# Two edge sorts on one core: swap masks in PSUM, joint predicated copies, another column layout, histograms in the first sort

### What is the reference?

```python
edge_index = jnp.stack([src, dst])
x = _layernorm(x + _L0_gnn_ref(x, edge_attr_2, src, dst, ...), axis=-1)
x = _layernorm(x + _L1_gnn_ref(x, edge_index), axis=-1)
x = _layernorm(x + _L2_gnn_ref(x, edge_index, edge_attr_16, ...), axis=-1)
x = _layernorm(x + _L3_gnn_ref(x, src, dst, L3_gnn_W, L3_gnn_b), axis=-1)
# inside a layer (0 as example): moments of z[src], z[dst]; attention per edge; sums per node
w = expv / denom[dst]
msg = w[:, None] * (z_src + ez)
return jax.ops.segment_sum(msg, dst, num_segments=N)
```

### Which lines change?

The swap mask moves from SBUF to two PSUM banks, and the transposes keep four banks where they had six. The two float words lie side by side, and one predicated copy moves a half of both; ScalarE's copies go by halves as well. Within a row, element bits are placed anew: the two highest of eleven stand lowest in the address, and in the transposed layout the block number does. The reads and writes of the transposes, the decoding and the stores follow the new order. The histograms run in the first block, between the stages of the first sort; the sizes of all computations stay.

```diff
--- before.py
+++ after.py
@@ -144,7 +144,8 @@
         table = [dram(f"table{l}", (NB * P, w)) for l, w in enumerate(TWL)]
         sums = [dram(f"sums{l}", (ROWS, w)) for l, w in enumerate(RW)]
 
-        ps = [top.enter_context(nc.psum_tensor(f"bank{i}", [P, 512], F32)) for i in range(8)]
+        banks = top.enter_context(nc.psum_tensor("banks", [P, 8 * 512], F32))
+        ps = [banks[:, i * 512:(i + 1) * 512] for i in range(8)]
 
         ident = sbt(top, "ident", [P, P])
         ones = sbt(top, "ones", [P, P])
@@ -179,8 +180,8 @@
         area = sbt(setup, "area", [P, 2 * NB * D])
         part_of = lambda at, n: area[:, at:at + n]
         key = [part_of(i * TC, TC) for i in range(2)]
-        load_e = [[part_of((2 + 2 * w + i) * TC, TC) for i in range(2)] for w in range(E2)]
-        swap = sbt(setup, "swap", [P, TC // 2], I32)
+        load_e = [part_of((2 + E2 * i) * TC, E2 * TC).rearrange("p (e c) -> p e c", e=E2) for i in range(2)]
+        swap = banks[:, 2 * 512:4 * 512].bitcast(I32)
         zeros = sbt(setup, "zeros", [P, W // 2])
 
         sorting = {}
@@ -226,53 +227,61 @@
 
         PLAN, SORTED, N_STAGES = sort_layout()
 
+        ROW_TOP = 2
+
+        def address_bit(j):
+
+
+            if in_rows(j):
+                return j - FREE + 4
+            return j + ROW_TOP if j < FREE - ROW_TOP else j - (FREE - ROW_TOP)
+
+        def way_bit(k, j):
+
+            if in_rows(j):
+                return address_bit(k) if k < LEVELS else None
+            return address_bit(k) if k < FREE else None
+
+        def in_order(a):
+
+            return a.rearrange("p (c h) -> p h c", h=1 << ROW_TOP)
+
+        def to_order(a):
+            return a.rearrange("p (h c) -> p h c", h=1 << ROW_TOP)
+
         def pairs(a, k, j):
 
...
+            c, d = address_bit(j), way_bit(k, j)
+            if d is None:
+                v = a.rearrange("p (x j l) -> p x j l", j=2, l=1 << c)
                 return [(v[:, :, 0, :], v[:, :, 1, :], True)]
...
+            if d == c + 1:
+                v = a.rearrange("p (x d j l) -> p x d j l", d=2, j=2, l=1 << c)
+                return [(v[:, :, w, 0, :], v[:, :, w, 1, :], w == 0) for w in range(2)]
+            if d > c:
+                v = a.rearrange("p (x d m j l) -> p x d m j l", d=2, j=2, l=1 << c, m=1 << (d - c - 1))
+                return [(v[:, :, w, :, 0, :], v[:, :, w, :, 1, :], w == 0) for w in range(2)]
+            v = a.rearrange("p (x j m d l) -> p x j m d l", d=2, j=2, l=1 << d, m=1 << (c - d - 1))
+            return [(v[:, :, 0, :, w, :], v[:, :, 1, :, w, :], w == 0) for w in range(2)]
 
         def swap_views(k, j):
 
...
+            c, d = address_bit(j), way_bit(k, j)
+            if d is None:
+                return [swap.rearrange("p (x l) -> p x l", l=1 << c)]
+            if d == c + 1:
+                v = swap.rearrange("p (x d l) -> p x d l", d=2, l=1 << c)
+                return [v[:, :, w, :] for w in range(2)]
+            if d > c:
+                v = swap.rearrange("p (x d m l) -> p x d m l", d=2, m=1 << (d - c - 1), l=1 << c)
+                return [v[:, :, w, :, :] for w in range(2)]
+            v = swap.rearrange("p (x m d l) -> p x m d l", d=2, m=1 << (c - d - 1), l=1 << d)
+            return [v[:, :, :, w, :] for w in range(2)]
 
         def halves(a, j):
...
+
+            v = a.rearrange("p e (x j l) -> p e x j l", j=2, l=1 << address_bit(j))
+            return [v[:, :, :, i, :] for i in range(2)]
 
         def between(n):
 
@@ -315,23 +324,17 @@
                 if loads:
                     ins_.then_inc(s["swap"], 1)
                     dve.wait_ge(s["swap"], n + 1)
-                    dve.wait_ge(s["copied"], E2 * (n + 1))
-                    low = 1 << (j - FREE if in_rows(j) else j)
-                    m = swap[:].rearrange("p (x l) -> p x l", l=low)
-                    for w in range(len(loads)):
-                        lo, hi = halves(loads[w][side_of(e, w)][:], j)
-                        to_lo, to_hi = halves(loads[w][1 - side_of(e, w)][:], j)
-                        V.copy_predicated(to_lo, m, hi)
-                        ins_ = V.copy_predicated(to_hi, m, lo)
+                    low = 1 << address_bit(j)
+                    m = swap.rearrange("p (x l) -> p x l", l=low)[:, None, :, :].to_broadcast([P, E2, TC // 2 // low, low])
+                    was, to = halves(loads[e["load_side"]], j), halves(loads[1 - e["load_side"]], j)
+                    for i in range(2):
+                        dve.wait_ge(s["copied"], 2 * n + i + 1)
+                        ins_ = V.copy_predicated(to[i], m, was[1 - i])
                 ins_.then_inc(s["stage"], 1)
                 if meanwhile:
                     for i in between(n):
                         meanwhile(i)
                 dve.wait_ge(s["stage"], e["ops"])
-
-        def side_of(e, w):
-
-            return e["load_side"]
 
         side = 0
         for e in PLAN:
@@ -355,14 +358,17 @@
                     continue
                 i, want, side, ops = e["move"]
                 pe.wait_ge(s["stage"], ops)
-                for a in [key[side]] + [t[e["load_from"]] for t in loads]:
+                words = [key[side]] + ([loads[e["load_from"]][:, w, :] for w in range(E2)] if loads else [])
+                for a in words:
                     for q in range(4):
-                        bank = ps[2 + used % 6]
-                        if used >= 6:
-                            pe.wait_ge(s["kept"], used - 5)
+                        bank = ps[4 + used % 4]
+                        if used >= 4:
+                            pe.wait_ge(s["kept"], used - 3)
                         for c in range(4):
-                            f = (4 * q + c) * P
-                            mm = PE.matmul(bank[:, c * P:(c + 1) * P], a[:, f:f + P], ident[:], start=True, stop=True,
+                            f = 4 * q + c
+                            from_ = a[:, f * P:(f + 1) * P] if want == "columns" else \
+                                a.rearrange("p (r c) -> p c r", c=TC // P)[:, f, :]
+                            mm = PE.matmul(bank[:, c * P:(c + 1) * P], from_, ident[:], start=True, stop=True,
                                            is_transpose=True, skip_group_check=True)
                         mm.then_inc(s["flipped"], 1)
                         used += 1
@@ -375,15 +381,19 @@
                 n, k, j = e["n"], e["k"], e["j"]
                 if e["move"] is not None:
                     i, want, side, ops = e["move"]
-                    for w, (a, to) in enumerate([(key[side], key[1 - side])] +
-                                                [(t[e["load_from"]], t[1 - e["load_from"]]) for t in loads]):
+                    for w, to in enumerate([key[1 - side]] + ([loads[1 - e["load_from"]][:, w, :] for w in range(E2)]
+                                                              if loads else [])):
                         for q in range(4):
                             act.wait_ge(s["flipped"], used + 1)
+                            bank = ps[4 + used % 4]
                             o_ = to[:, q * 512:(q + 1) * 512]
+                            if want == "columns":
+                                o_ = to.rearrange("p (r c) -> p c r", c=TC // P)[:, 4 * q:4 * q + 4, :]
+                                bank = bank.rearrange("p (c r) -> p c r", r=P)
                             if w == 0 and want == "rows" and k < LEVELS:
-                                ins = AC.activation(o_, ps[2 + used % 6][:], ACT.Copy, scale=sign[:, k - FREE:k - FREE + 1])
+                                ins = AC.activation(o_, bank, ACT.Copy, scale=sign[:, k - FREE:k - FREE + 1])
                             else:
-                                ins = AC.copy(o_, ps[2 + used % 6][:])
+                                ins = AC.copy(o_, bank)
                             ins.then_inc(s["kept"], 1)
                             used += 1
                 if loads:
@@ -392,8 +402,9 @@
                         act.wait_ge(s["kept"], used)
                     elif e["ops"] > 1:
                         act.wait_ge(s["stage"], e["ops"] - 1)
-                    for t in loads:
-                        AC.copy(t[1 - e["load_side"]][:], t[e["load_side"]][:]).then_inc(s["copied"], 1)
+                    was, to = halves(loads[e["load_side"]], j), halves(loads[1 - e["load_side"]], j)
+                    for i in range(2):
+                        AC.copy(to[i], was[i]).then_inc(s["copied"], 1)
 
 
         ready = {k: sem(f"ready_{k}") for k in "ds"}
@@ -466,50 +477,23 @@
             a, b = key[SORTED][:].bitcast(I32), key[1 - SORTED][:].bitcast(I32)
             link(V.tensor_scalar(b, a, 31, -2147483648, ALU.arith_shift_right, ALU.bitwise_or))
             link(V.tensor_tensor(a, a, b, ALU.bitwise_xor))
-            V.tensor_scalar(load_e[0][0][:].bitcast(I32), a, (1 << EID_BITS) - 1, None,
```

(83 more changed lines are left out.)

### What did one profiled run look like?

The page is one execution under the profiler, slowest core; times in us unless marked ns, Lnnn a source line. Parts: engine busy times, 40 slices in busy tenths (PEclk is TensorE's granted clock), DMA queues, the critical chain, the costliest instruction groups (busy, mean ns, idle before and its releaser), DMA issues. The chain is left out here.

```text
span 13013.6 us, 59233 instructions
## 1 busy us (share of the span) xinstructions
PE 2469.7 (19%) x11516; PEld 1936.9 (15%) x11516; DVE 6021.0 (46%) x14953; ACT 2182.5 (17%) x3584; POOL 8914.2 (68%) x8546
## 2 busy tenths in 40 slices
PE   0133333340000000000000002666664320000000
PEld 0122222230000000000000002555553320000000
DVE  8899899882022222231111113777775341222222
ACT  0133333310011111112222210111111000111110
POOL 0388888887677777757777766777776007777775
PEclk8555555555555555555555556888887555555555
DMA  4000000011222222212222212333332011222221
GB/s 176 18 11 11 10 10 10 10 39 13 33 54 56 56 54 56 48 41 52 53 52 53 53 39 57 86 88 86 87 86 66 4 13 38 55 54 55 55 53 40
DMA packets 709445, 627.99 MB, mean 48 GB/s; under 512 B 455376, under 2 KB 538473, under 8 KB 708211
## 3 DMA queue, kind: packets, MB, share of 16 engines
q0 software_dynamic: 273056, 240.52, 11.5%
q1 hardware_dynamic: 434320, 372.85, 9.1%
q10 hardware_dynamic: 1728, 11.11, 0.2%
HBM read 319.01 MB, written 304.83 MB: 48 GB/s over the span
## 5 line engine op out<-in xcount | busy, mean ns | idle before, releaser
L1061 POOL DMA_INDIRECT l_rows<-table,l_sources x4704 | 4444.6, 945 | 1542.8 <-issue 1433.4
L534 POOL DMA_INDIRECT e_rows<-in_rec,base x1568 | 2296.9, 1465 | 479.0 <-issue 477.5
L1061 POOL DMA_INDIRECT l_pair<-table,l_slab x1568 | 1504.4, 959 | 482.9 <-issue 470.1
L1254 DVE TENSOR_TENSOR_SCAN l_totals<-l_factor,bank 128x510 f32<-128x510 f32 (+3 forms) x672 | 752.6, 1161 | 1692.6 <-ACT bank L1407 1691.7
L1185 DVE TENSOR_TENSOR l_score<-l_rows,base 128x14 f32<-128x14 f32 x224 | 44.5, 199 | 2786.2 <-DMA l_rows<-table,l_sources 2786.2
L1370 PE MATMUL bank<-ident,l_kept 128*65 128x128 f32 (+2 forms) x4 | 1.9, 463 | 6859.1 <-DVE junk L1303 6859.1
L1417 ACT COPY l_kept<-l_totals 128x476 f32<-128x476 f32 (+3 forms) x672 | 638.8, 967 | 3301.2 <-DVE l_totals L1254 3291.4
L1370 PEld LDWEIGHTS bank<-ident,l_kept 128*65 128x65 f32 (+2 forms) x4 | 0.7, 170 | 6860.0 <-DVE junk L1303 6860.0
L680 PE MATMUL bank<-Z 125*128 125x98 bf16 x3200 | 620.9, 366 | 1369.7 <-DVE Z L663 1369.7
L396 ACT COPY area<-area 128x2048 f32<-128x2048 f32 x342 | 636.5, 1908 | 1310.7 <-DVE area L325 1228.5
L314 DVE TENSOR_TENSOR area<-area 128x512 f32<-128x512 f32 (+1 forms) x936 | 800.6, 908 | 36.7 <-ACT area L384 26.8
(11 more groups left out here) (309 smaller groups left out, 6061.2 us busy)
## 6 DMA issues: line engine op xcount, KB each, us to landing
l_rows<-table,l_sources POOLq DMA_INDIRECT x4704
sums<-l_kept SPq DMA_DIRECT2D x112, 476.0 KB, 3.0
sums<-l_kept SPq DMA_DIRECT2D x224, 231.0 KB, 3.5
sums<-l_kept SPq DMA_DIRECT2D x112, 462.0 KB, 2.6
seeds<-zeros SPq DMA_DIRECT2D x130, 392.0 KB
sums<-l_kept SPq DMA_DIRECT2D x112, 448.0 KB, 2.5
l_pair<-seeds SPq DMA_DIRECT2D x224, 224.0 KB, 3.3
e_rows<-in_rec,base POOLq DMA_INDIRECT x1568
```

The source lines that it names most:

```text
L534: GP.indirect_dma_start(e_rows[:, u, g, :], None, A["rec16"], bass.IndirectOffsetOnAxis(e_ids[:, s * G16 + g:s * G16 + g + 1], 0)).then_in ...
L1061: GP.indirect_dma_start(pair[:, u, g, 0:D] if gated else rows[:, u, g, :], None, table[l], bass.IndirectOffsetOnAxis(at, 0)).then_inc(rows ...
L1254: V.tensor_tensor_scan(flat(totals[:, s % 2, h, 0:n, :]), flat(factor[:, s % 2, 0:n, :]), flat(fresh[s % 2][h][:, 0:n, :]), 0.0, ALU.mult, ...
```

### What were the times without the change?

| what | us |
|---|---|
| median of 3 runs | 13018.68 (13015.28 to 13032.13) |
| profiled execution, time | 13015.36 |
| profiled execution, span | 13013.6 |
| first block, until its last VectorE work is stored | about 529 |
| first gather of edge records issued | 533.73 |
| last VectorE work of the second sort, L624 | 2733.85 |
| last gather of edge records issued | 3307.23 |
| store of the node table, L901 | 3311.36 |
| VectorE busy / GpSimd busy, whole span | 6021.0 / 8914.2 |

### Faster or slower?

New time over old: 0.9881, so faster.

The changed kernel takes 12868.18 us in the median of 4 runs (12864.13 to 12873.86) where the kernel before takes 13022.35 us (13015.28 to 13032.13): ratio 0.9881, interval 0.9864 to 0.9899, 154 us less.

A forecast was written before the change was run, and what follows sets the result against it. The prediction took GpSimd's gathers to bound the second stage, and VectorE the first, which gates them. +405 us before the gathers and -485 us in them gave -80 us, 12940 us, range 12875 to 13010 us.

The forecast's parts named there:

- The second stage ends with GpSimd, and VectorE's savings there do not reach the end by themselves: Second stage: 1,568 gathers take 2,776 us in all; VectorE waits 325 us, so its savings count only through the gathers.
- The histograms add 405 us to the first block: First stage, 529 us long: 200 histogram steps of 2.1 us move in, making it about 934 us.
- A copy with its mask in PSUM leaves the gathers alone, as a scan with one operand in PSUM does: Second stage: with the mask in PSUM, a predicated copy should be like the scan beside which a gather lasted 0.94 us.
- Copies and histograms together give the gathers 485 us back: Second stage: of 816 us that gathers lose beside VectorE, 485 come back, so the gathers take 2,290 us.
- 816 us lost beside VectorE: Second stage: undisturbed, 1,568 gathers with gaps take 1,960 us at 1.25 us each; the other 816 us are lost.
- 91 beside the moments: Second stage: the rest of the 816 us, after 485 and 240, was put on the moments, an estimate.
- The sum, 80 us less: Whole kernel: +405 us before the gathers and -485 us in them give -80 us, 12940 us; faster had 0.79.
- 240 us stay lost to the second sort's comparisons and minima: Second sort: 240 of the 816 us that gathers lose were put on comparisons and minima, an estimate.
- Layout and joint copies bring little by themselves: Second stage: they shorten VectorE's part to about 1,950 us, still less than the gathers, so they bring little.
- If a predicated copy holds GpSimd up wherever its mask stands, the time ends near 13320 us: Second stage: joint copies cost gathers about 400 us, only the histograms' 140 us come back; slower had 0.13.

### Why the forecast had the direction and half the size

The main cause of the 154 us: with the swap mask in PSUM the predicated copies of the second sort no longer hold up GpSimd's gathers, which end the stage. Putting the mask alone back into SBUF in the changed kernel lengthened the gathers from 2234.4 to 2599.8 us and the kernel from 12868 to 13248 us; putting it alone into PSUM in the kernel before (with four transposing banks in place of six, as in the change) shortened the gathers from 2774.4 to 2283.6 us and the kernel to 0.9736 of its time. The moved histograms worked against that: they start the gathers 402 us later and are worth 102 us to them, so that the changed kernel without that move took 12581 us.

- *The second stage ends with GpSimd, and VectorE's savings there do not reach the end by themselves.* Right. VectorE waited 325 us for the end of the stage before and 306 us after, though its second sort had shrunk from 2170 to 1647 us.
- *The histograms add 405 us to the first block.* Right: the first gather moved from 533.73 to 940.61 us, 407 us, of which 402 go with the histograms alone (in the kernel before, 403). A histogram step costs about 2.1 us of VectorE in the first sort as in the second.
- *A copy with its mask in PSUM leaves the gathers alone, as a scan with one operand in PSUM does.* Right: 0.94 us for a gather beside such a copy, 2.0 to 2.1 us beside the same copy with an SBUF mask. In the traces of the second sort, of 2,047 gathers that met a copy with its mask in PSUM (three kernels) none lasted over 1.0 us; of 1,319 that met one with its mask in SBUF (the other three) 1,073 did. A gather counts here as meeting the VectorE instruction at work 0.11 us after it began. The Trainium skill, "SBUF — State Buffer", section "Who interferes with whom", says that a VectorE instruction with two SBUF inputs contends with a GpSimd instruction that reads SBUF, and one with at most one SBUF input, outside certain fast modes, does not; the two runs that moved the mask alone agree. The same page of the Trainium skill, section "SBUF: two separate sides", says that whichever of the two starts first gets the shared pair of ports for its whole instruction and the other waits; no run here shows VectorE held: its 128x1024 minimum took 1218 ns in the first sort, with no gather beside it, and 1219 ns in the second.
- *Copies and histograms together give the gathers 485 us back.* This is the term that was mis-sized: it measured 540.0 us. Of the 816 us lost beside VectorE (814 by the measured gaps) the forecast left 331 lost, 240 beside the second sort's comparisons and minima and 91 beside the moments; 274 us stayed lost, 201 in the second sort and 73 outside of it. The split was further off. About 140 us of the 485 were meant for the histograms, the rest, about 345 us, for the copies. In the changed kernel the mask's place is worth 365 us, in the kernel before 491 us; the histograms are worth 102 us with masks in PSUM and 284 us with masks in SBUF. The step that failed is the sharing-out itself: the 816 lost microseconds were handed to VectorE's operations in shares that add up, and they don't. That the sum came within 55 us of the measured one is in part luck: the layout and the joint copies, which it put at nothing, took 53 to 110 us away again. One order of the edits that was run through is 284 us for the histograms, minus 110 us for layout and joint copies, plus 365 us for the mask, together 540; in the other order it is 491 us for the mask, minus 53 us for layout and joint copies, plus 102 us for the histograms, again 540.
- *The sum, 80 us less.* The two profiled spans differ by 151 us. Of the 71 us between, 55 are the term just named, 5 the shorter way from the last gather to the layers, and 13 fall in the layers and are not put down to the change; the later begin, 407 us and not 405, takes 2 off. The 7 us by which the time lies below the range are fewer than those 13.
- *240 us stay lost to the second sort's comparisons and minima.* Too much: the whole second sort still cost the gathers 201 us, where 739 us were lost before. A gather still takes about 1.97 us beside a comparison or a minimum, but the free time beside the copies lies between them.
- *Layout and joint copies bring little by themselves.* No run took them alone out of the changed kernel. Where the mask stands in SBUF they cost. With the histograms moved and masks in SBUF, VectorE's second sort took 1650 us with them and 1813 us without, and yet the gathers took 2599.8 us with them and 2490.3 us without. In the timeline with joint copies and an SBUF mask, one gather came to its end per copy of 2.4 us. Where VectorE bounds the stage they pay: with histograms in the second sort and masks in PSUM the layers began at 2915.51 us with them and at 3022.93 us without.
- *If a predicated copy holds GpSimd up wherever its mask stands, the time ends near 13320 us.* It did not happen, but the mechanism was the right one for a mask in SBUF: the changed kernel with its mask back in SBUF took 13247.81 us. (The forecast's own terms, 405 us added, 140 back and 55 more beside the copies, give 13339 and not 13320.)

What the forecast did not ask was whether all parts of the change pull the same way. It had both numbers, 405 us added and 140 us given back by the histograms, and did not say that the kernel without that part would be faster. With the histograms left in the second sort and all else changed it took 12581.03 us, 0.9647 of before, and the last gather and VectorE's last operation of that stage ended 15 us apart (2875 and 2890 us).

Why the shares do not add up can in part be followed in the traces. A held gather ends about 0.8 us after the end of the VectorE instruction that it met (one of 7.12 us from 2877.74 us on, beside an instruction that ended at 2884.04 us). In the second sort, 722 of the 736 gathers of the kernel before that lasted over 1.0 us, and all 267 of the changed kernel, ended 0.6 to 0.9 us after that one instruction; the other 14 were held up longer, up to 10.0 us, and make 93 of the 742 us that gathers lasted above 0.94 us there. So a held gather as a rule pays the rest of one instruction, whichever that is, and what one operation no longer costs is in part taken by another. With the mask moved from SBUF to PSUM in the changed kernel, the 453 us lost beside copies went away, but the loss beside comparisons and minima rose from 118 to 202 us. With the histograms moved out of the kernel before, the 146 us lost beside them went away and 134 us beside the other operations with them; with masks in PSUM it was 110 us beside them, and the other operations' loss rose by 10. What decides which instruction a gather meets stays open: no run varied the length of one operation alone.

### What carries over to other kernels?

When GpSimd issues many small transfers beside a busy VectorE, count them against their undisturbed pace first (here 1.25 us each); what is above that is lost to VectorE's operations with two SBUF operands, and moving one operand of the commonest one to PSUM can be worth more than making that operation faster. Before work is moved out of a stage, compare what it costs where it goes with what it frees on the engine that ends the stage, not on the engine that does the work: here 402 us against 102 us. Losses to contention are not a budget that can be shared out among operations; take one away in each surrounding that matters.

### What did the runs show of the hardware?

- With the mask in SBUF, the kernel with joint copies of 128x2048 gave 866 gathers in 1650 us of second sort (1.90 us each), the one with twice as many separate copies of 128x1024 gave 1083 in 1813 us (1.67 us each), both without histograms beside them. The two differ in the column layout as well, and no run parted it from the length of the copies.
- The predicated copy is as fast with its mask in PSUM as in SBUF: 2597 and 2605 ns for 128x2048.
- In the kernel before, some predicated copies took twice the time of others of the same shape. The timeline of the kernel before shows 1.14 us from one copy to the next in one stage, and 2.27 us in a following one, which compares nearer neighbours; the mean was 1600 ns. After the change all copies together are busy for 869.7 us, where they took 1094.2 us (547.2 + 547.0) for the same elements.

```profile
1504.39 1.23 DVE L324 COPY_PREDICATED area<-swap,area 128x1024 f32<-128x1024 int32 x1
...
1505.53 1.22 DVE L325 COPY_PREDICATED area<-swap,area 128x1024 f32<-128x1024 int32 x1
...
1514.43 2.47 DVE L325 COPY_PREDICATED area<-swap,area 128x1024 f32<-128x1024 int32 x1
...
1516.70 2.47 DVE L324 COPY_PREDICATED area<-swap,area 128x1024 f32<-128x1024 int32 x1
```

- ScalarE's copies out of PSUM became slower where the new layout has them write with a stride: 876 ns in the mean for 128x512 in the second sort (1060 ns with the stride, 616 ns without), where they took 613 ns; it shows at the moves alone, where VectorE waits for them.
